# Moving four output-seed matmuls to the tower's entry, and one VectorE diagonal ahead of a centring

### What is the reference?

```python
h = tok(x)                                   # b + sum over 4 context tokens of a table row: (8, 256, 1024)
h = h + attn(layernorm(h))                   # the tower
h = h + ffn(layernorm(h))                    # quantised gated FFN, 1024 -> 512 -> 1024

def attn(x):
    h = x @ Win.T + bin                      # 1024 -> 128
    for l in range(4):
        y = silu(layernorm(h, ln1_w, ln1_b))
        h = h + sconv(y, phz, lc) * scl      # decaying complex scan over the tokens
        y = silu(layernorm(h, ln2_w, ln2_b) @ W1.T + b1)
        h = h + y @ W2.T + b2                # 128 -> 512 -> 128
    return layernorm(h, lnl_w, lnl_b) @ Wout.T + bout   # 128 -> 1024
```

### Which lines change?

The definition of the seeds moves up. Seeds 0 to 2 of tile 0 are issued on TensorE at the entry of the tower, after tile 1's convolution bias and before tile 0's first MLP turn; seed 3 is issued after tile 0's first MLP. In a steady slot in which the MLP tile leads, VectorE makes the MLP tile's diagonal directly after that tile's centring, and the convolution tile's centring comes behind it. The first steady slot, in which the convolution leads, keeps its order.

```diff
@@ tensor @@
             mlp_biases(0, 0)
             norm_bias(BANK_TURN3, ln2_b[:, 0:1])
             conv_bias(1, 0)
+
+            for q in range(3):
+                output_seed(0, q)
             mlp_turn(0, 0)
             seed(1)
             conv_turn(1, 0)
...
             mlp_down(0, 0, 0)
             conv_add(1, 0)
             mlp_down(0, 0, 1)
+            output_seed(0, 3)
...
             for n in range(FIRST_STEADY, LAST_SLOT):
-
-                if n >= LAST_SLOT - 4:
-                    output_seed(0, n - LAST_SLOT + 4)
                 slot(*phases(n), n == FIRST_STEADY)
@@ vector, slot @@
                 elif m:
                     mlp_centred(*m)
-                    if c:
-                        conv_centred(*c)
                 if m:
                     mlp_norm(*m)
                 if c:
                     if not c_first:
+                        conv_centred(*c)
                         conv_norm(*c)
                     conv_scan(*c)
```

More of the change, by code:

```diff
@@ L612, in slot, with output_seed @@
                     mlp_down(*m, 1)
+            def output_seed(t, q):
+                h, cut = q // 2, HALF // 2
+                bank, at = psum[:, PAIR_H1[t] + h, :], ROW_BOUT + h * HALF
+                if q % 2 == 0:
+                    t_.matmul(bank, bias_ones[:, :], bias_rows[:, at:at + HALF], start=True, stop=False,
+                              skip_group_check=True)
+                t_.matmul(bank[:, q % 2 * cut:(q % 2 + 1) * cut], ident[:, :], h0[:, t, q * cut:(q + 1) * cut],
+                          start=False, stop=False, skip_group_check=True)
             tok_float_bias(0)
```

### What does the profiler show before the change?

The page is one execution under the profiler, slowest core; times in us unless marked ns, Lnnn a source line. Parts: engine busy times, 40 slices in busy tenths (PEclk is TensorE's granted clock), DMA queues, the critical chain, the costliest instruction groups (busy, mean ns, idle before and its releaser), DMA issues.

```text
span 110.3 us, 1505 instructions; the slowest of 8 cores (109.0 to 110.3 us)
## 1 busy us (share of the span) xinstructions
PE 86.9 (79%) x487; PEld 59.9 (54%) x493; DVE 84.0 (76%) x295; ACT 37.5 (34%) x79; POOL 31.6 (29%) x51
## 2 busy tenths in 40 slices
PE   0299999988966968799999999999865967657520
PEld 0129745933856948688878787877422224322200
DVE  6789997989984579576967696708399996989791
ACT  1357301300401213121221404040747998743300
POOL 4572443321023247424152332301206000000530
PEclk9999999999996799999999999999999599999997
DMA  2489999976998989999999940000000000000054
GB/s 34 49 265 230 288 318 281 279 192 163 265 325 245 243 97 235 145 157 175 160 172 172 160 98 9 0 0 0 0 0 0 0 0 0 0 0 9 0 203 177
DMA packets 5770, 14.20 MB, mean 129 GB/s; under 512 B 1537, under 2 KB 1793, under 8 KB 5378
## 3 DMA queue, kind: packets, MB, share of 16 engines
q0 software_dynamic: 1584, 7.34, 30.7%
q1 hardware_dynamic: 3888, 6.72, 24.5%
q10 hardware_dynamic: 290, 0.04, 0.3%
HBM read 16.17 MB, written 1.05 MB: 156 GB/s over the span
## 4 chain that ended last, share of the span: by engine, by line
PE 48%; DVE 30%; ACT 8%; POOL 4%; issue 4%; DMA 3%; ACTq 1%; DVEq 0%
PE psum L571 9%; PE psum L584 7%; PE psum L530 6%; PE psum L484 5%; PE psum L548 4%; PE psum L627 4%; PE psum L477 3%; POOL rs L265 3%; DMA tok_row<-in_rows 3%; DVE st_row L895 2%; DVE mv L900 2%; ACT part L413 2%; PE psum L671 2%; DVE n L905 2%; ACT q_t L419 2%
## 5 line engine op out<-in xcount | busy, mean ns | idle before, releaser
L265 POOL TENSOR_TENSOR rs<-mv,half_exp 128x1 f32<-128x1 f32 x22 | 13.4, 618 | 37.6 <-DVE mv L900 37.6
L530 PE MATMUL psum<-rdiag,n 128*128 128x128 f32 x36 | 8.4, 335 | 4.1 <-DVE rdiag L911 3.8
L343 ACT COPY z<-psum 128x128 f32<-128x128 f32 x8 | 2.1, 267 | 24.9 <-PE psum L530 24.9
L571 PE MATMUL psum<-z,w 128*128 128x128 f32 x64 | 10.0, 304 | 0.4 <-ACT z L343 0.4
L584 PE MATMUL psum<-w,hid 128*128 128x128 f32 x64 | 10.2, 287 | 0.0
L256 POOL DMA_INDIRECT part<-in_tok_table,tok_rows x8 | 7.9, 982 | 8.0 <-DMA part<-in_tok_table,tok_rows 5.2
L484 PE MATMUL psum<-part,ident 128*128 128x512 f32 x20 | 9.6, 621 | 0.0
L571 PEld LDWEIGHTS psum<-z,w 128*128 128x128 f32 x64 | 8.6, 209 | 1.6 <-ACT z L343 1.5
L530 PEld LDWEIGHTS psum<-rdiag,n 128*128 128x128 f32 x36 | 5.8, 203 | 6.6 <-DVE rdiag L911 6.0
L584 PEld LDWEIGHTS psum<-w,hid 128*128 128x128 f32 x64 | 8.4, 194 | 1.4 <-ACT hid L348 1.3
L895 DVE BATCH_NORM_STATS2 st_row<-psum 128x6 f32<-128x128 f32 x16 | 4.7, 296 | 4.1 <-PE psum L584 2.1
(11 more groups left out here) (161 smaller groups left out, 193.8 us busy)
## 6 DMA issues: line engine op xcount, KB each, us to landing
w<-in_w SPq DMA_DIRECT2D x8, 256.0 KB, 6.1
wg<-in_wg POOLq DMA_DIRECT2D x1, 1024.0 KB, 13.6
wu<-in_wu POOLq DMA_DIRECT2D x1, 1024.0 KB, 18.4
wd<-in_wd POOLq DMA_DIRECT2D x1, 1024.0 KB, 24.1
out<-part SPq DMA_DIRECT2D x4, 256.0 KB, 2.2
win<-in_win SPq DMA_DIRECT2D x1, 512.0 KB
wout<-in_wout SPq DMA_DIRECT2D x1, 512.0 KB, 8.4
inv_g<-in_inv_gate SPq DMA_DIRECT2D x1, 512.0 KB, 9.2
```

The costliest lines, as they stand in the source:

```text
L265: g.tensor_tensor(rs[:, t, :], mv[:, t, 1:2], half_exp[:, 0:1], ALU.pow).then_inc(s("ln_rstd", t), 1)
L530: return t_.matmul(psum[:, bank, 0:P], src[:, t, :], rdiag[:, t, :], start=False, stop=True, skip_group_check=True)
L571: last = t_.matmul(psum[:, BANK_W1 + k // 2, k % 2 * P:(k % 2 + 1) * P], w1[:, l, k * P:(k + 1) * P], z[:, t, :], start=False, stop=True, ...
```

### What were the times without the change?

| what | value |
|---|---|
| time, median of 3 runs | 113.41 us (112.86 to 113.59) |
| the profiled execution's own time | 112.41 us |
| span of its slowest core (core 2) | 110.3 us |
| spans of cores 0 to 7 | 110.3, 109.6, 110.3, 110.1, 109.0, 109.5, 109.5, 109.9 us |
| granted TensorE clock, cores 0 to 7 | 0.966, 0.974, 0.963, 0.980, 0.975, 0.980, 0.980, 0.980 |
| busy share, core 2: TensorE, VectorE, ScalarE, GpSimd | 79%, 76%, 34%, 29% |
| chain that ended last, by engine | TensorE 48%, VectorE 30%, ScalarE 8%, GpSimd 4%, DMA 3% |

### What did the forecast say?

The prediction took a loop through the convolution to bound the steady slots (0 to 0.2 us over five) and expected 0.3 to 0.5 us from the entry's clock: 0.5 us in sum, 113.41 to 112.9 us, range 112.2 to 113.6 us.

### Faster or slower?

The kernel now needs 0.69% less time.

The changed kernel took 112.27 us (median of 20 runs, 111.73 to 113.30); the kernel before took 113.44 us in the same comparison (20 runs, 112.55 to 115.75). The ratio to before is 0.9931, with a 95% interval of 0.9908 to 0.9953: about 0.8 us (0.0069 x 113.44 = 0.78) were gained. The ratio leaves out disturbed runs, of which before had more, and so it is closer to 1 than the quotient of the medians.

A forecast was written before the change was run, and what follows sets the result against it.

The forecast's parts named there:

- The clock stays up: Entry of the tower: seeds of some 1.8 us just fit TensorE's 1.94 us idle gap and should keep its clock high.
- What a fall costs: First MLP at the entry, core 2: eight products take 1.91 us instead of 1.16; with the turn about 1.0 us lost.
- What of it the slowest core gets back: Entry of the tower: the slowest core gains perhaps 0.3 to 0.5 us, other cores lying 0.2 to 0.4 us behind it.
- Taking the seeds out of the slots: Steady slots: removing the 0.59 us seed frees TensorE, but the period of 5.16 us stays within 0.05 us.
- VectorE's order: Steady slots: the MLP's diagonal comes about 0.2 us forward; with the seeds gone too, 0 to 0.2 us over five slots.
- The way to a slower end: Convolution's diagonal pushed back 0.1 us in each of five slots while the clock falls at the entry all the same: 113.9 us.
- the step by which GpSimd's second result would not move: Steady slots: neither removing seeds nor the new order moves GpSimd's second deviation, ending at 50.92 us, which the convolution's diagonal follows.

### Why was the prediction right in direction and low in size?

The main cause of the measured gain is TensorE's clock at the entry of the tower. Before, TensorE idled for 1.94 us ahead of tile 0's first MLP turn, and on some cores its granted clock then stood at 0.50 (1.2 instead of 2.4 GHz) for the first MLP: the eight products took 1.91 us on such a core and 1.06 us on one that kept the clock. By the cores' mean clocks this happened on 58 of the 144 cores in 18 executions of the kernel before, and in each of those 18 executions the slowest core was one of them. With three seeds in the gap it happened on 0 of 160. With the seeds moved but VectorE's order as before it happened on 0 of 80, and with the seeds put at the entry and also left in the slots, so that nothing was saved anywhere, on 0 of 80. Together the 20 executions of these two kernels took 112.56 us on average and the same 18 of the kernel before 112.97: a gain of 0.41 us (95% interval 0.15 to 0.67, by resampling the executions). With the seeds left out altogether it happened on 27 of 64, and the ratio to before was 1.0020 (0.9967 to 1.0074). So it is the filled gap that counts, not the work taken out of the slots.

- **The clock stays up (held).** The prediction said that the seeds, some 1.8 us, would just fit the gap and keep the clock. They run from 31.69 to 33.58 us on the slowest core after, the turn follows 0.21 us of idle time later, and the clock is 1.00.
- **What a fall costs (a little high).** The prediction took about 1.0 us from the stretched matmuls of one core. From the tower's input to the second MLP copy, the fallen cores of before took 19.25 and 19.59 us and the others 18.61 to 18.63: 0.63 and 0.97 us. The core from which it read the 1.0 us lost 0.63.
- **What of it the slowest core gets back (the reason failed, the size is open).** The prediction said that the slowest core would gain only 0.3 to 0.5 us from the clock, as only two cores had fallen and others stood 0.2 to 0.4 us behind. This reason failed. It came from a single execution, in which the first unfallen core was one that had got its tower input latest of all (22.59 us, against 21.43 to 22.27 for the others). Over the 18 executions of before, one to seven cores fell in each, 40% in all (58 of 144), and their median span was 110.6 us against 109.5 for the rest. The size is measured less sharply. The whole gain is 0.78 us by the ratio; less the tower's 0.15, about 0.6 us would be the clock's. The two kernels that have only the filled gap gained 0.41 us (0.15 to 0.67), which is in the predicted 0.3 to 0.5. So it stays open whether this term was too small; if it was not, its reason was wrong and its size right by luck. The forecast gain of 0.5 us in all lies just under the measured interval (0.0047 x 113.44 = 0.53, up to 0.0092 x 113.44 = 1.04), and the median of 112.27 us lies low in the forecast range.
- **Taking the seeds out of the slots (held: nothing).** With the seeds gone a slot lasts 5.15 us, as with them. TensorE idles 0.57 us ahead of the MLP's turn instead, because it waits for VectorE's diagonal.
- **VectorE's order (held in size, by another path).** The prediction allowed 0 to 0.2 us over the steady slots, and said that GpSimd's second inverse deviation, for which the convolution waits, would not end earlier. With the new order alone the tower, from ScalarE's second MLP copy to its first copy of the final norm, took 30.88 to 30.90 us instead of 31.02 to 31.05, as in the full change. The MLP's products do start about 0.17 us earlier in a slot (2.38 us after its first statistics, 50.73 - 48.35, against 51.78 - 49.23 = 2.55), but the convolution's loop closes the slot: its diagonal waits for GpSimd's second inverse deviation, and then come the scan and the addition. What shortened the loop is that second deviation itself: it took 0.08 us less in the first slot in which the MLP leads and 0.017 us less in each of the four behind it, 0.08 + 4 x 0.017 = 0.15 us. So the step by which GpSimd's second result would not move failed.
- **The way to a slower end (did not come).** The prediction feared that the convolution's centring, now behind the MLP's diagonal, would push the convolution's own diagonal back by 0.1 us in each slot while the clock fell all the same. The centring starts at 49.74 us, and the diagonal at 50.06, 0.04 us behind GpSimd's end at 50.02. In every one of these slots, before and after, it starts 0.03 to 0.04 us behind that end, so it was not pushed back.

The Trainium skill's page "TensorE: Matmul & The Clock Gate", section "What's actually happening", says that the array has the two speeds of 1.2 and 2.4 GHz and that a monitor sets them by how busy the array has recently been, running free of the kernel's start. The rows agree with the first point: the granted clock is 0.50 or 1.00 on either side of a change. They fit the second: of the 24 profiled cores that had this gap, 1.93 to 1.95 us on each, seven fell and 17 did not.

### What carries over to other kernels?

Idle time of TensorE that costs nothing by the chain of waits can still cost it its clock afterwards, as the gap of 1.94 us did here; look at the granted clock in the stretch behind each gap, core by core. Work that is needed later anyway and depends on nothing, such as a bias or a residual put into a free bank, is a good filler for such a gap. Where the clock falls on some cores and not on others, the slowest of eight nearly always pays (in 32 of 34 executions of the three kernels with an empty gap): judge its worth by the share of cores over several executions and not by the cores of one profile.

### What was not expected?

The tower's 0.15 us from VectorE's order comes from GpSimd. The convolution's inverse deviation in the first slot in which the MLP leads, GpSimd's timeline on core 7, first before, then after:

```profile
44.55 0.64 POOL L265 TENSOR_TENSOR rs<-mv,half_exp 128x1 f32<-128x1 f32 x1 [0.44 <-DVE mv L900]
```

```profile
44.34 0.55 POOL L265 TENSOR_TENSOR rs<-mv,half_exp 128x1 f32<-128x1 f32 x1 [0.44 <-DVE mv L901]
```

In the four slots behind it the second deviation took 563 to 568 ns before and 547 to 548 ns after, over all cores, and 547 to 550 ns with the new order alone. The Trainium skill's page "GPSIMD Engine Reference", section "8. Key points", says that GpSimd shares its SBUF interfaces with VectorE and meets contention from some of its instructions. In either order one of VectorE's diagonals and a centring run beside this deviation, and no run here isolated them, so the cause stays open.

The head of the FFN, from the first `xb` to the first `sl`, takes one of two times on a core, mostly 14.62 or 14.90 us, before and after alike. Of the eight profiled cores one had the longer time before and four (14.83 to 14.91) after, the slowest core 7 among them. The granted clock tells them apart. Busy time by stretch after, first core 7 (14.91 us), then core 2 (14.62 us):

```profile
84.00:86.00 2.00, 1.65 (x8) 0.56 (x6) 1.93 (x5) 1.70 (x4) 0.37 (x2) 1.00 0.00 0
90.00:92.00 2.00, 2.00 (x13) 1.21 (x12) 1.65 (x4) 1.23 (x3) 0.00 (x0) 0.54 0.00 0
```

```profile
84.00:86.00 2.00, 2.00 (x6) 0.73 (x5) 1.93 (x5) 2.00 (x3) 0.00 (x0) 0.50 0.00 0
90.00:92.00 2.00, 2.00 (x16) 0.95 (x13) 1.09 (x4) 1.74 (x4) 0.00 (x0) 1.00 0.00 0
```

In the six profiles 15 of 48 cores have the longer time, and on each of them the clock falls 10.8 to 11.9 us behind the first `xb`, some 3 to 4 us ahead of the first `sl`. On the other 33 it falls 6.0 to 7.3 us behind the first `xb` (29 cores) or not at all in the head (4 cores). So the longer time comes with the late fall on every core; that the fall causes it is not shown, as no run set it apart. With the seeds at the entry 10 of 24 cores had the longer time and without them 5 of 24; whether the change shifts these odds was not tried.
